# Scores and softmax of three tiles placed between the second group's projections

### What is the reference?

```python
def attention(x, w_qkv, w_out):          # 12 query heads, 3 key/value heads, 64 wide
    qkv = x @ w_qkv
    q, k, v = jnp.split(qkv, [NQ * HD, (NQ + NKV) * HD], axis=-1)
    q = apply_rope(q, cos, sin)
    k = apply_rope(k, cos, sin)
    scores = jnp.einsum('bhqd,bhkd->bhqk', q, k) / jnp.sqrt(jnp.float32(HD))
    scores = jnp.where(causal[None, None], scores, jnp.finfo(scores.dtype).min)
    attn = jax.nn.softmax(scores, axis=-1)
    out = jnp.einsum('bhqk,bhkd->bhqd', attn, v)
    return out @ w_out

h = x + attention(rms_norm(x, norm1_w), w_qkv, w_out)
out = h + moe_ffn(rms_norm(h, norm2_w), ...)
```

### What was edited?

On TensorE, the second group's loop over projections is unrolled, and the scores of tiles 0, 1 and 2, the transposes of tiles 0 and 1, and the product with the values of tile 0 are placed between its units. The loop over tiles then starts at tile 3, with each step one tile less behind the scores than before. The programs of ScalarE (exponentials, copies) and VectorE (maxima, scaling, rotations) are reordered in the same way. The bodies of the functions are as before.

```diff
@@ -523,18 +523,19 @@
                     last = mm(slot[:, b, 0:cols], const("swap"), raw[:, n % 2, b, 0:cols], start=True, stop=True)
                 last.then_inc(S["qk2_swapped"], 1)
 
-            for g in range(GROUPS):
+            def turn_rows2(g):
                 pe.wait_ge(S["x_normed"], 2 + g + 1)
                 rows_to_columns(xn, g, ("x1_t", g), "x_turned", ("x_t_ready", 4 + 2 * g + 2))
-                if g == 0:
-                    project_out1(1)
-                pe.wait_ge(S["x_t_ready"], 4 + 2 * g + 1)
-                for u in range(4):
-                    project_qk2(g, u)
-                    if u:
-                        swap_qk2(g, u - 1)
-                project_split(x_t, wv2_sb, g, ("v2", g), "v2_done", ("v2_copied", g + 1))
-                swap_qk2(g, 3)
+
+            turn_rows2(0)
+            project_out1(1)
+            pe.wait_ge(S["x_t_ready"], 4 + 1)
+            for u in range(4):
+                project_qk2(0, u)
+                if u:
+                    swap_qk2(0, u - 1)
+            project_split(x_t, wv2_sb, 0, ("v2", 0), "v2_done", ("v2_copied", 1))
+            swap_qk2(0, 3)
 
             pe.wait_ge(S["masks_made"], 1)
 
@@ -596,25 +597,39 @@
                               start=(c == 0), stop=(c == 5))
                 last.then_inc(S["attn2_done"], 1)
 
+            turn_rows2(1)
+            pe.wait_ge(S["x_t_ready"], 4 + 2 + 1)
+            project_qk2(1, 0)
+            pe.wait_ge(S["qk2_rotated"], 4)
+            masked_scores2(0)
+            project_qk2(1, 1)
+            swap_qk2(1, 0)
+            masked_scores2(1)
+            project_qk2(1, 2)
+            swap_qk2(1, 1)
+            turn_probs2(0)
+            project_qk2(1, 3)
+            swap_qk2(1, 2)
+            masked_scores2(2)
+            project_split(x_t, wv2_sb, 1, ("v2", 1), "v2_done", ("v2_copied", 2))
+            swap_qk2(1, 3)
+            pe.wait_ge(S["v2_copied"], 1)
+            attend2(0)
+            turn_probs2(1)
             pe.wait_ge(S["o2_t_blank"], 2)
-            for t in range(TILES):
-                pe.wait_ge(S["qk2_rotated"], 4 * (t // GROUP) + 4)
+            pe.wait_ge(S["qk2_rotated"], 8)
+            for t in range(GROUP, TILES):
                 masked_scores2(t)
-                if t >= 3:
-                    pe.wait_ge(S["v2_copied"], (t - 3) // GROUP + 1)
-                    attend2(t - 3)
-                if t >= 4:
-                    project_out2(t - 4)
-                if t >= 2:
-                    turn_probs2(t - 2)
-            attend2(TILES - 3)
-            project_out2(TILES - 4)
-            turn_probs2(TILES - 2)
-            turn_probs2(TILES - 1)
+                if t == GROUP + 1:
+                    pe.wait_ge(S["v2_copied"], 2)
+                attend2(t - 2)
+                project_out2(t - 3)
+                turn_probs2(t - 1)
             attend2(TILES - 2)
             project_out2(TILES - 3)
+            turn_probs2(TILES - 1)
+            project_out2(TILES - 2)
             attend2(TILES - 1)
-            project_out2(TILES - 2)
             project_out2(TILES - 1)
 
 
@@ -1115,17 +1130,17 @@
 
 
             act.wait_ge(S["norm_cols_loaded"], 16)
-            for g in range(GROUPS):
-                columns(("x1_t", g), 2 + g + 1, g, x_t, "x_t_ready", norm=0)
-                for u in range(4):
-                    n = 4 * g + u
-                    act.wait_ge(S["qk2_done"], n + 1)
-                    if n >= 2:
-
-                        act.wait_ge(S["qk2_swapped"], n - 1)
-                        act.wait_ge(S["qk2_cos"], n - 1)
-                    cols = live_cols(g)
-                    fn(raw[:, n % 2, :, 0:cols], slot_of[("qk2", g, u)][:, :, 0:cols], ACT.Copy).then_inc(S["qk2_raw"], 1)
+            def raw2(g, u):
+                n = 4 * g + u
+                act.wait_ge(S["qk2_done"], n + 1)
+                if n >= 2:
+
+                    act.wait_ge(S["qk2_swapped"], n - 1)
+                    act.wait_ge(S["qk2_cos"], n - 1)
+                cols = live_cols(g)
+                fn(raw[:, n % 2, :, 0:cols], slot_of[("qk2", g, u)][:, :, 0:cols], ACT.Copy).then_inc(S["qk2_raw"], 1)
+
+            def values2(g):
                 act.wait_ge(S["v2_done"], g + 1)
                 src = by_tile(slot_of[("v2", g)])
                 for i, t in enumerate(group_tiles(g)):
@@ -1133,6 +1148,12 @@
                         last = fn(v2_image(t * PER_TILE + n), src[:, i, :], ACT.Copy, scale=const("image", ROWS)[:, n:n + 1])
                 last.then_inc(S["v2_copied"], 1)
 
+            columns(("x1_t", 0), 2 + 1, 0, x_t, "x_t_ready", norm=0)
+            for u in range(4):
+                raw2(0, u)
+            values2(0)
+            columns(("x1_t", 1), 2 + 2, 1, x_t, "x_t_ready", norm=0)
+
             def exps2(t):
 
                 act.wait_ge(S["below_max2"], t + 1)
@@ -1164,16 +1185,23 @@
                 fn(pt3[0:rows, t % PB].rearrange("p q n -> p (q n)"), slot_of[("probs_t3", t)][0:rows, 0, 0:4 * ROWS],
                    ACT.Copy).then_inc(S["probs_t3"], 1)
 
-            for t in range(TILES):
+            raw2(1, 0)
+            exps2(0)
+            raw2(1, 1)
+            exps2(1)
+            raw2(1, 2)
+            turned_probs2(0)
+            raw2(1, 3)
+            exps2(2)
+            values2(1)
+            columns2(0)
+            turned_probs2(1)
+            for t in range(GROUP, TILES):
                 exps2(t)
-                if t >= 3:
-                    columns2(t - 3)
-                if t >= 2:
-                    turned_probs2(t - 2)
-            columns2(TILES - 3)
-            turned_probs2(TILES - 2)
+                columns2(t - 2)
+                turned_probs2(t - 1)
+            columns2(TILES - 2)
             turned_probs2(TILES - 1)
-            columns2(TILES - 2)
             columns2(TILES - 1)
 
 
@@ -1489,8 +1517,6 @@
             rotated(0, 2)
             rotated(0, 3)
             x2_rows(1)
-            for u in range(4):
-                rotated(1, u)
 
             def negative_max(n, unit, src, per):
 
@@ -1540,15 +1566,20 @@
                 v.tensor_tensor(hh[:, t, :], slot_of[("attn2", t)][0:ROWS, 0, 0:E], x2[:, t, :], ALU.add).then_inc(
                     S["hh_ready"], 1)
 
-            for t in range(TILES):
+            below_max2(0)
+            rotated(1, 0)
+            below_max2(1)
+            scaled_probs2(0)
+            rotated(1, 1)
+            rotated(1, 2)
+            below_max2(2)
+            scaled_probs2(1)
+            rotated(1, 3)
+            for t in range(GROUP, TILES):
                 below_max2(t)
-                if t >= 1:
-                    scaled_probs2(t - 1)
-                if t >= 4:
-                    out_rows2(t - 4)
+                scaled_probs2(t - 1)
+                out_rows2(t - 3)
             scaled_probs2(TILES - 1)
-            for t in range(TILES - 4, GROUP):
-                out_rows2(t)
             for g in range(GROUPS):
                 if g:
                     for t in group_tiles(g):
```

### Where does the old version spend its time?

The page is one execution under the profiler, slowest core; times in us unless marked ns, Lnnn a source line. Parts: engine busy times, 40 slices in busy tenths (PEclk is TensorE's granted clock), DMA queues, the critical chain, the costliest instruction groups (busy, mean ns, idle before and its releaser), DMA issues.

```text
span 420.9 us, 6912 instructions
## 1 busy us (share of the span) xinstructions
PE 325.9 (77%) x2703; PEld 255.0 (61%) x2703; DVE 218.2 (52%) x649; ACT 104.0 (25%) x234; POOL 81.5 (19%) x96
## 2 busy tenths in 40 slices
PE   4969298667999999740699999911589944979995
PEld 4935146563568897730599999911468833646663
DVE  1777807646767443358422222218952397455554
ACT  0054221011334232310322333200542412510110
POOL 0312600012640000110755542210000011000000
PEclk9988679959998599955599999965555875989999
DMA  8990000005000000640289995038000000000001
GB/s 259 320 332 12 0 0 3 2 0 168 1 2 2 0 2 2 238 166 1 71 243 332 314 312 196 30 105 268 0 2 2 3 1 2 0 1 2 0 2 43
DMA packets 21933, 36.15 MB, mean 86 GB/s; under 512 B 2683, under 2 KB 16683, under 8 KB 21771
## 3 DMA queue, kind: packets, MB, share of 16 engines
q1 hardware_dynamic: 20017, 31.30, 23.3%
q0 software_dynamic: 1824, 4.36, 3.1%
q10 hardware_dynamic: 58, 0.03, 0.0%
HBM read 32.67 MB, written 3.13 MB: 85 GB/s over the span
## 4 chain that ended last, share of the span: by engine, by line
PE 60%; DVE 25%; DMA 5%; issue 4%; ACT 3%; POOL 2%; SPq 1%; POOLq 0%; DVEq 0%
PE slot L716 6%; PE slot L732 5%; PE slot L639 5%; PE slot L721 4%; DVE stats L1316 4%; PE slot L561 3%; PE slot L667 3%; PE slot L595 3%; PE slot L374 3%; PE slot L509 2%; PE slot L644 2%; DVE xn L1339 2%; PE slot L587 2%; PE slot L796 2%; DMA area_a<-patches 2%
## 5 line engine op out<-in xcount | busy, mean ns | idle before, releaser
L983 POOL TENSOR_TENSOR rstd<-var_eps,half_neg 111x3 f32<-111x3 f32 x20 | 17.3, 866 | 208.4 <-DVE var_eps L1323 94.9
L1671 DVE TENSOR_TENSOR area_c<-area_c,slot 128x384 f32<-128x384 f32 x19 | 10.5, 554 | 51.4 <-ACT area_c L1211 51.4
L639 PE MATMUL slot<-x_t,area_a 128*128 128x333 f32 (+1 forms) x72 | 23.2, 468 | 3.3 <-DVE area_c L1693 2.9
L1065 POOL DMA_INDIRECT ys_dram<-area_c,area_d x19 | 18.7, 983 | 32.6 <-DVE area_c L1678 32.6
L1055 POOL DMA_INDIRECT area_c<-xs_dram,area_d x19 | 20.1, 1059 | 25.1 <-issue 25.1
L763 PE MATMUL slot<-ident_bf,xn 111*96 111x111 bf16 x24 | 3.2, 305 | 24.7 <-DVE xn L1731 24.7
L1693 DVE TENSOR_TENSOR area_c<-area_c,slot 128x333 f32<-128x333 f32 (+1 forms) x18 | 7.5, 460 | 26.1 <-ACT area_c L1226 26.1
L667 PE MATMUL slot<-area_b,area_c 128*111 128x192 f32 (+1 forms) x108 | 20.9, 336 | 0.0
L639 PEld LDWEIGHTS slot<-x_t,area_a 128*128 128x128 f32 x72 | 14.2, 210 | 10.5 <-issue 6.8
L1199 ACT ACTIVATE area_c<-slot,norm_wide_sb 128x128 f32<-128x128 f32 x38 | 11.9, 363 | 31.6 <-PE slot L705 31.6
L667 PEld LDWEIGHTS slot<-area_b,area_c 128*111 128x111 f32 (+1 forms) x108 | 15.4, 165 | 5.1 <-issue 5.1
(11 more groups left out here) (274 smaller groups left out, 732.8 us busy)
## 6 DMA issues: line engine op xcount, KB each, us to landing
area_e<-w_gate_up SPq DMA_DIRECT2D x12, 576.0 KB, 6.3
area_a<-w_gate_up SPq DMA_DIRECT2D x7, 576.0 KB, 5.7
area_e<-w_down SPq DMA_DIRECT2D x12, 288.0 KB, 5.2
area_a<-patches SPq DMA_DIRECT2D x6, 336.0 KB, 10.2
area_a<-w_down SPq DMA_DIRECT2D x7, 288.0 KB, 4.5
area_b<-patch_cols SPq DMA_DIRECT2D x2, 999.0 KB, 8.8
area_a<-w SPq DMA_DIRECT2D x1, 1728.0 KB, 10.0
area_c<-ys_dram SPq DMA_DIRECT2D x4, 252.0 KB, 4.3
```

Source lines behind the costliest of these rows:

```text
L639: mm(slots[side][:, g, 0:live_cols(g)], w13_wide[:, e, side * FF1:(side + 1) * FF1], x_t[:, 0, gcols(g, live_cols(g))], start=True, stop=F ...
L983: nc.gpsimd.tensor_tensor(rstd[:, norm, gt(g)], ve[:, norm, gt(g)], half_neg[:, gt(g)], ALU.pow).then_inc(S["norm_rstd"], 1)
L1065: nc.gpsimd.indirect_dma_start(ys_dram, bass.IndirectOffsetOnAxis(ap=dest_u[:, n:n + 1], axis=0), yb[:, n % YB, :], None).then_inc(S[f"blo ...
```

### How long did it take before?

| what | value |
|---|---|
| time, median of 3 runs | 425.74 us (422.48 to 428.9) |
| profiled execution, time and span | 422.7 and 420.9 us |
| busy in the span: PE, DVE, ACT, POOL | 325.9, 218.2, 104.0, 81.5 us |
| mean granted TensorE clock | 0.821 of full speed |
| first product of the second group's queries and keys | at 116.44 us |
| first scores of the second attention | at 129.17 us |
| end of its last output projection | 174.88 us |

### Faster or slower?

New time over old: 0.9858, so faster.

The kernel after takes 417.07 us (median of 4 runs, 416.04 to 419.36), the kernel before in the same comparison 424.11 us (421.81 to 428.9); the ratio is 0.9858, with a 95% interval of 0.9817 to 0.9899. The ratio and its interval leave out executions more than 1.5% above the fastest of their kernel, which the medians keep: here the one of 428.9 us, without which the median before is 422.48 us (and in the experiments four of 13 before and one of ten with the scores back to back). The profiled execution took 418.0 us with a span of 416.2, against 422.7 and 420.9 before.

The account below looks back on a forecast made before the run. TensorE was taken to set the pace, with the gain coming from its clock: 425.7 us less 6 us of regained clock plus 0.8 us of new waits gives 420.5 us, range 415.5 to 427.

Parts of the forecast that it names:

- TensorE sets the pace, and overlapping the softmax with projections has almost no idle time to fill: Between 110 and 175.3 us: TensorE busy 63.13 of 65.30 us, so overlapping three tiles' softmax with projections fills little.
- The clock holds once the scores have wide products around them, and about 6 us come back: Score tiles up to 2, between 259-column projections or swaps: clock holds, about 6 of 6.8 us lost return.
- New waits of 0.5 to 1 us: In the reordered stretch: copies and rotations queue, and the last output projection waits, costing 0.5 to 1 us.
- The forecast wait of the last output projection for its own copy: At the last output projection: it now waits for its own copy, within the 0.5 to 1 us of new waits.
- the queueing of the second group's copies behind exponentials, and of its rotations behind maxima: Second group: raw copies queue on ScalarE, rotations on VectorE, within the 0.5 to 1 us of new waits.
- The sum: Whole kernel: everything behind the stretch moves with its end, 425.7 - 6 + 0.8 = 420.5 us.
- The way to slower, a fall among the projections and a longer half-speed stretch,: Among the projections: clock falls already there, half-speed stretch grows by ten microseconds, costing 5 us and ending at 431 us.

### Why was the prediction right, and which part of it missed?

The main cause of the gain is TensorE's clock. In the kernel before, three tiles of scores, 24 products of 37 columns each, ran back to back, and in the third the granted clock fell from full speed (2.4 GHz) to half (1.2 GHz), for about 13.6 us (133.9 to 147.5). In the kernel after, projections stand between these tiles, and the clock stays at 1.00 over the whole stretch, which is counted here from the turning of the second group's rows to columns to the first turning for the router (114.17 to 174.68 us before, 116.35 to 171.37 after). TensorE's busy time in it falls from 58.34 to 52.31 us. The runs show which order of products lets the clock fall and which holds it; whether it is the 37 columns of the scores or something else about them that does it, they do not separate.

- *TensorE sets the pace, and overlapping the softmax with projections has almost no idle time to fill.* Right. TensorE was idle for 2.17 of 60.51 us before and for 2.71 of 55.02 us after; the overlap took no idle time away. With the order of before and nothing but three throwaway products of 512 columns ahead of each of the score tiles 0 to 2, the kernel took 418.42 us, a ratio to the old kernel of 0.9866 (interval 0.979 to 0.9941); the change itself has 0.9858 (0.9817 to 0.9899). The overlap is not needed for the gain.
- *The clock holds once the scores have wide products around them, and about 6 us come back.* Right. The change saved 6.03 us of busy time; the old order with the nine throwaway products had a stretch of 56.11 us, so it saved 60.51 - 56.11 us and had paid 1.95 us for them (nine more lengthened it by 1.95 us), which makes 6.35. The converse holds too: with the scores of tiles 0 to 2 back to back in the new order, the clock fell in the third of them again (twelve score products went from 1.36 to 2.41 us), the stretch grew by 3.62 us, and the kernel took 421.44 us. One detail was off: not every tile has 259 columns on both sides. Behind the third tile's scores stands the projection of the values, of 192 columns, and the clock held there too.
- *New waits of 0.5 to 1 us.* The size fits, one of the two sources was wrong. Compared with the old order at held clock (the stretch with the nine throwaway products, less their own time: 56.11 - 1.95 = 54.16 us) the new one takes 55.02, so it costs 0.86 us: 0.54 us of idle time and 0.32 us of busy time. The forecast wait of the last output projection for its own copy is there, with 0.46 us. But the queueing of the second group's copies behind exponentials, and of its rotations behind maxima, which was to cost TensorE time as well, cost it nothing: from the second projection of that group to 161 us TensorE's timeline lists no wait. The other 0.09 us of idle time stands ahead of the first scores. The 0.32 us of busy time lie, by the starts in the two timelines, in the second group's projections of queries and keys (0.15 us), its swaps (0.09 us) and its projection of the values (0.07 us); why these take longer in the new order stays open.
- *The sum.* 5.2 us of gain were forecast, and the stretch is 5.49 us shorter. The time itself, 417.07 us, lies 3.4 us below the forecast of 420.5, and most of that is the value it counted from, 425.7 us: the kernel before has a median of 422.48 us over the executions that enter the ratio, 5.4 us above 417.07. The profiled executions are 4.7 us apart (422.7 and 418.0), because the unchanged code took 2.2 us more ahead of the stretch and 1.4 us less behind it; these parts differ as much between other kernels that share them.
- *The way to slower, a fall among the projections and a longer half-speed stretch,* did not happen, with the scores spread out. With the scores back to back among the projections the clock did fall, but came back after about 7 us, so the half-speed stretch was shorter than before and not longer.

The Trainium skill, page "TensorE: Matmul & The Clock Gate", Part 1 on the clock gate, says that the gate has two levels and follows how busy the array has been. The two levels agree with the trace: away from a change its clock column has 1.00 or 0.50, and the same products take 1.36 or 2.45 us. The same page's section on HAM oscillation ascribes falls of the clock to idle gaps, as in waiting for DMA. That agrees with another place of the kernel before, where TensorE had waited 3.05 us for VectorE: four products then took 2.38 us instead of 1.28, and the clock was 0.50 from 104 to 106 us. At the fall among the scores the measurement says otherwise: TensorE counts as busy for 5.00 of 5.00 us from 130 to 135 us, and throwaway products between the score tiles were enough to stop it. Pauses between single products, which busy time with its modelled ends need not show, are not excluded by that.

```profile
102.89 2.38 PE L509 MATMUL slot<-x_t,wqk_sb 128*128 128x333 f32 x4 [3.05 <-DVE z L1339]
...
107.84 1.28 PE L509 MATMUL slot<-x_t,wqk_sb 128*128 128x333 f32 x4
```

### What carries over to other kernels?

Read the granted clock window by window also where TensorE is busy all the time: a run of narrow products, like these scores, may halve it, and then the same instructions show nearly twice their length. Spread such runs between wide products that have to be done anyway; where there are none, a few throwaway products are a cheap fix and a quick test of the cause (nine cost 1.95 us here and gave back 6.35). Beyond what holds the clock they only add their time.

### What did the runs show that was not expected?

- How long the clock stayed low differed with what followed, in one trace each: 6.8 us with projections behind the scores (125.8 to 132.6 us), 13.6 us with transposes, more scores and products with the values (133.9 to 147.5 us). Three throwaway products right behind the third tile's scores, which the kernel before already has at 136.90 us ahead of its transposes, did not bring it back: they ran at half speed (1.48 us, 0.81 at full).
- A real gap of TensorE did less than the narrow products: all six traces have a wait of about 1.5 us ahead of the second group's first projection, and in all of them the clock is 1.00 from 115 to 125 us, around it. The wait of 3.05 us earlier in the kernel before was followed by a fall.
- The scores of later tiles need no projections of queries and keys around them. With the products with the values, the output projection, three throwaway products and the transposes between them, the clock is 1.00 for tiles 3 to 5 in the kernel after, and from 150 us on in the kernel before.
